# First projections and first maxima of the wide attention moved into the stage of the second experts

## The edit

The state of the first wide units (weights, q, k, v, maxima, their semaphores) moves into a class `WideHeads` that is opened ahead of `block_experts`. `block_experts` loads 256 columns of each of Wq, Wk, Wv beside its own weights and takes 23 steps of the wide attention, one behind each expert of groups t = 4 and later: projections of unit 0, its 16 maxima, its send, projections of unit 1. Units 0 and 1 belong to batch 0, whose `x_chn` is ready by then. From t = 4 on, of the three small PSUM banks two form the buffer of these steps and the third serves the turns. `wide_attention` begins with the scores of unit 0. TensorE waits for the full wide weights at its first projection (of unit 2), VectorE for `bo`, `gamma` and `beta` at the first `rows` step; ScalarE's wait is gone. `mid` is now a part of `x_mid`.

```diff
-def block_experts(core):
+def block_experts(core, after):
...
+    NARROW, early, three_banks = nb, ahead_of(after.first_plan()), None
     for b in range(nb):
         for t in range(HALF * b, HALF * (b + 1)):
+            if t == NARROW:
+                three_banks, plan = plan, []
...
                     plan += late[:1]
                     late = late[1:]
+                    if t >= NARROW:
+                        plan += early[:1]
+                        early = early[1:]
...
+    plan = with_banks(three_banks, 3, LEFT) + [(("narrow",), None, None)] + with_rings(
+        plan, (1, LEFT), (1, {f"next_{kind}": rule for kind, rule in after.released().items()}))
+    side = small_banks[:, 0:2, :]
...
             top.begin_on_sp()
+            after.begin_on_sp()
+            sp.wait_ge(*after.zeroed.at(2))
...
+                elif kind in ("next_project_q", "next_project_k", "next_project_v"):
+                    u, n = args[0], kind[-1]
+                    if new(turn.kept, HALF):
+                        pe.wait_ge(*turn.kept.at(HALF))
+                    if new(after.loaded, 16 * after.N_LOADS):
+                        pe.wait_ge(*after.loaded.at(16 * after.N_LOADS))
+                    after.project_on_pe(n, u, after.first_w[n][:, u * P:(u + 1) * P], side)
+                elif kind == "next_max":
+                    after.max_on_pe(pe, new, *args, side)
+                elif kind == "next_send":
+                    after.send_on_pe(pe, *args, side)
...
+    def first_plan(self):
+
+        return self.project(0) + [("max", 0, t) for t in range(self.TILES)] + [
+            ("send", 0)] + self.project(1)
...
-    plan = project(0) + [("max", 0, t) for t in range(TILES)] + [("send", 0)] + project(1)
+    plan = []
     for u in range(len(units)):
...
         @block.tensor
         def _(pe):
             new = Fresh()
-            pe.wait_ge(*loaded.at(16 * N_LOADS))
-            pe.wait_ge(*ones_set.at(1))
+            pe.wait_ge(*heads.ones_set.at(1))
...
+                    if new(loaded, 16 * N_LOADS):
+                        pe.wait_ge(*loaded.at(16 * N_LOADS))
+                    heads.project_on_pe(n, u, wide_w[n][:, m * P:(m + 1) * P], side)
...
         @block.scalar
         def _(a_):
-            a_.wait_ge(*loaded.at(16 * N_LOADS))
-            a_.wait_ge(*scale_made.at(2))
...
+        core.gates = sbuf("gates", [P, n_batch * NT, E2])
+        wide = WideHeads(core)
+        block_experts(core, wide)
+        wide_attention(core, wide)
+        wide.st.close()
+        entmax_experts(core)
```

More of the change, by code:

```diff
@@ L2990, in block_experts @@
     plan += late
-    plan = with_banks(plan, 3, {"route": lambda: (router.done, 1),
-                                "gate_rows": lambda c: (gate_rows.kept, c + 1),
-                                "turn": lambda c: (turn.kept, c + 1)})
+    assert not early
+    LEFT = {"route": lambda: (router.done, 1), "gate_rows": lambda c: (gate_rows.kept, c + 1),
+            "turn": lambda c: (turn.kept, c + 1)}
+    held = [LEFT[kind](*args) for kind, *args in three_banks if kind in LEFT][-3:]
+    plan = with_banks(three_banks, 3, LEFT) + [(("narrow",), None, None)] + with_rings(
+        plan, (1, LEFT), (1, {f"next_{kind}": rule for kind, rule in after.released().items()}))
+    side = small_banks[:, 0:2, :]
+    plan = [(step, 2 if step[0] == "turn" and n >= len(three_banks) else i, left)
+            for n, (step, i, left) in enumerate(plan)]
     with nc.Block() as block:
@@ L3002, in _ @@
             top.begin_on_sp()
+            after.begin_on_sp()
+            sp.wait_ge(*after.zeroed.at(2))
+            for (kind, *args), i, left in plan:
+                if kind == "next_send":
+                    after.send_on_sp(sp, *args)
         @block.tensor
@@ L3010, in _ @@
                     pe.wait_ge(*left[0].at(left[1]))
-                if kind == "route":
+                if kind == "narrow":
+                    for sem, n in held:
+                        if new(sem, n):
+                            pe.wait_ge(*sem.at(n))
+                elif kind in ("next_project_q", "next_project_k", "next_project_v"):
[9 more added lines that the diff above has]
+                    after.send_on_pe(pe, *args, side)
+                elif kind == "route":
                     router.on_pe(pe, xc, n_tiles, bank)
@@ L3032, in _ @@
         def _(v):
+            new = Fresh()
             for (kind, *args), i, left in plan:
-                if kind == "route":
+                if kind == "narrow":
+                    after.scale_on_dve(v)
+                elif kind == "next_project_q":
+                    after.cast_q_on_dve(v, *args)
+                elif kind == "next_project_v":
+                    after.values_on_dve(v, *args, side)
+                elif kind == "next_max":
+                    after.max_on_dve(v, new, *args, side)
+                elif kind == "next_send":
+                    after.send_on_dve(v, *args, side)
+                elif kind == "route":
                     router.on_dve(v, 0, n_tiles, small_banks[:, i, :], logits[:, :, :])
@@ L3094, in _ @@
             for (kind, *args), i, left in plan:
-                if kind == "route":
+                if kind == "next_project_q":
+                    if new(after.scale_made, 2):
+                        a.wait_ge(*after.scale_made.at(2))
+                    after.project_q_on_act(a, *args, side)
+                elif kind == "next_project_k":
+                    after.project_k_on_act(a, *args, side)
+                elif kind == "route":
                     a.wait_ge(*stepped.at(2))
@@ L3105, in _ @@
                     turn.on_act(a, c, xc[:, c * BANK:(c + 1) * BANK], small_banks[:, i, :])
+        @block.gpsimd
+        def _(pool):
+            after.begin_on_pool()
     st.close()
@@ L3198, with __init__, project, released @@
 PAIRS = H // 2
-def wide_attention(core):
+class WideHeads:
+    SLOTS, TILES, PRODUCTS, N_LOADS = 3, HALF * NT, 12, 8
+    def __init__(self, core):
+        self.st = st = Stage(core, "wide0")
+        self.core, self.inp, self.nc = core, core.inp, core.nc
+        self.units = [(b, m) for b in range(core.n_batch) for m in range(PAIRS)]
+        self.own = [slice(a * WIDE, (a + 1) * WIDE) for a in range(2)]
+        self.first_w = {n: st.sbuf(f"w{n}", [P, 2 * P]) for n in "qkv"}
+        self.bq, self.bk, self.scale = (st.sbuf(n, [P, PAIRS]) for n in ("bq", "bk", "scale"))
+        self.bv = st.sbuf("bv", [P, H * WIDE])
+        self.q = [st.sbuf(f"q{i}", [P, T]) for i in range(self.SLOTS)]
+        self.k = [st.sbuf(f"k{i}", [P, T]) for i in range(self.SLOTS)]
+        self.v_tok = [st.sbuf(f"v_tok{i}", [P, NT, C]) for i in range(self.SLOTS)]
+        self.q_bf, self.k_bf = st.sbuf("q_bf", [P, T], BF16), st.sbuf("k_bf", [P, T], BF16)
+        self.ones_bf = st.sbuf("ones_bf", [P, P], BF16)
+        self.max_rows = [st.sbuf(f"max_rows{i}", [P, T], BF16) for i in range(2)]
+        self.max_parts = st.sbuf("max_parts", [P, 2, NT, HALF])
+        self.neg_max = st.sbuf("neg_max", [P, 2 * NT])
+        self.max_hi, self.max_lo = (st.sbuf(n, [2 * NT, P], BF16) for n in ("max_hi", "max_lo"))
+        (self.loaded, self.scale_made, self.zeroed, self.ones_set, self.projected, self.q_kept, self.k_kept,
+         self.v_kept, self.q_cast, self.k_cast, self.max_scored, self.maxed, self.joined, self.max_turned,
+         self.hi_kept, self.lo_kept, self.row_sent, self.scored, self.weighted) = (
+             st.sem(n) for n in (
+                 "loaded", "scale_made", "zeroed", "ones_set", "projected", "q_kept", "k_kept", "v_kept",
+                 "q_cast", "k_cast", "max_scored", "maxed", "joined", "max_turned", "hi_kept", "lo_kept",
+                 "row_sent", "scored", "weighted"))
+    def project(self, u):
+        return [("project_q", u), ("project_k", u), ("project_v", u)]
+    def first_plan(self):
+        return self.project(0) + [("max", 0, t) for t in range(self.TILES)] + [
+            ("send", 0)] + self.project(1)
+    def released(self):
+        return {"project_q": lambda u: (self.q_kept, u + 1),
+                "project_k": lambda u: (self.k_cast, u + 1),
+                "project_v": lambda u: (self.v_kept, u + 1),
+                "max": lambda u, t: (self.maxed, self.TILES * u + t + 1),
+                "send": lambda u: (self.lo_kept, u + 1)}
+    def two(self, ap):
+        return ap.rearrange("p (h t) -> p h t", h=HALF)
+    def begin_on_sp(self):
+        nc, inp = self.nc, self.inp
+        for n in "qkv":
+            nc.sync.dma_start(self.first_w[n][:, :], inp[f"L3_attn_W{n}_t"][:, 0:2 * P]).then_inc(
+                *self.loaded.up(16))
+        for dst, name in ((self.bq, "bq_c"), (self.bk, "bk_c")):
+            nc.sync.dma_start(dst[:, :], inp[f"L3_attn_{name}"][:, :]).then_inc(*self.loaded.up(16))
+        for a in range(2):
+            nc.sync.dma_start(self.scale[self.own[a], :], inp["L3_attn_adaptive_scale_c"][
```

(150 more changed lines are left out.)

105 lines of the change are left out of this document (17 added, 88 removed).

## What the kernel has to compute

```python
# end of layer 2: experts and two normalisations
h = gelu(einsum('bsd,edf->bsef', x1, W1) + b1)          # E=8, FF=512
y = einsum('bsef,efd->bsed', h, W2) + b2
x = _layernorm(x + _layernorm(x1 + einsum('bse,bsed->bsd', comb, y), g2, be2))
# start of layer 3: wide attention
Q = (x @ Wq.T + bq).reshape(B, N, 16, 64)
K = (x @ Wk.T + bk).reshape(B, N, 16, 64)
V = (x @ Wv.T + bv).reshape(B, N, 16, 64)
scores = einsum('bnhd,bmhd->bhnm', Q, K) * (64 ** -0.5 * adaptive_scale)
w = softmax(scores, axis=-1)
attn = einsum('bhnm,bmhd->bnhd', w, V)
```

## The kernel as it stood

| | before |
|---|---|
| time of the profiled execution | 5956.9 us |
| span of the profiled execution | 5955.1 us |
| TensorE (PE) busy | 5515.6 us (93%) |
| VectorE (DVE) busy | 4035.8 us (68%) |
| ScalarE (ACT) busy | 2747.2 us (46%) |
| GpSimd (POOL) busy | 1089.8 us (18%) |
| granted TensorE clock, whole span | 0.949 |

### One profiled run, no edit

One profiled execution on the slowest core, in us unless ns is written; L12 is line 12 of the kernel. 1 busy time (PEld: TensorE's weight loads), 2 busy tenths in 40 slices (PEclk: granted clock), 3 DMA queues, 4 the chain that ended last, 5 costly groups with the idle time before them and its releaser, 6 DMA issues. The chain is left out here.

```text
span 5955.1 us, 87145 instructions
## 1 busy us (share of the span) xinstructions
PE 5515.6 (93%) x32386; PEld 2785.2 (47%) x32386; DVE 4035.8 (68%) x7079; ACT 2747.2 (46%) x4392; POOL 1089.8 (18%) x731
## 2 busy tenths in 40 slices
PE   6999997789999999999999899979999999997999
PEld 2333333445477777742222377633333433434676
DVE  7888885775677777779989422367777777773412
ACT  4656665222233333357777534334444344442333
POOL 0110100220022232310120000023433333341000
PEclk7999998788999999999999899989999999998999
DMA  4211210001211111111111100000000000001000
GB/s 87 45 31 29 40 20 11 0 0 33 41 29 27 27 32 21 36 21 32 36 36 25 30 1 1 1 23 14 13 12 12 12 12 12 12 15 36 4 4 8
DMA packets 119335, 131.32 MB, mean 22 GB/s; under 512 B 44772, under 2 KB 68116, under 8 KB 118596
## 3 DMA queue, kind: packets, MB, share of 16 engines
q1 hardware_dynamic: 118408, 125.07, 10.1%
q10 hardware_dynamic: 504, 0.69, 0.1%
HBM read 102.29 MB, written 22.07 MB: 21 GB/s over the span
## 5 line engine op out<-in xcount | busy, mean ns | idle before, releaser
L3540 DVE TENSOR_REDUCE wide_max_parts<-wide_p 128x2 f32<-128x1024 f32 x512 | 613.8, 1219 | 133.2 <-PE wide_p L3444 120.8
L732 ACT ACTIVATE attn_w<-l_p 128x512 f32<-128x512 f32 x1024 | 549.3, 597 | 276.1 <-DVE l_p L1176 152.0
L2488 PE MATMUL caus_p<-caus_x_one,big 128*128 128x129 f32 x4608 | 639.8, 286 | 0.0
L583 DVE TENSOR_REDUCE l_max_parts<-l_p 128x2 f32<-128x1024 f32 x512 | 601.8, 1218 | 47.5 <-PE l_p L559 43.1
L2572 ACT ACTIVATE big<-caus_p 128x512 f32<-128x512 f32 (+3 forms) x768 | 345.5, 489 | 573.2 <-PE caus_p L2474 417.7
L583 DVE TENSOR_REDUCE rot_max_parts<-rot_p 128x2 f32<-128x1024 f32 x488 | 574.0, 1218 | 49.8 <-PE rot_p L559 47.5
L2488 PEld LDWEIGHTS caus_p<-caus_x_one,big 128*128 128x128 f32 x4608 | 590.2, 198 | 35.6 <-issue 2.2
L2932 ACT ACTIVATE moe_hidden<-moe_experts,moe_b 128x512 f32<-128x512 f32 x512 | 351.0, 687 | 527.0 <-PE moe_experts L2920 526.9
L3463 PE MATMUL wide_p<-wide_q,wide_k 64*128 64x512 f32 x2048 | 529.2, 595 | 0.0
L3643 ACT ACTIVATE attn_w<-wide_p 128x1024 f32<-128x1024 f32 x342 | 350.1, 1024 | 354.6 <-PE wide_p L3463 351.0
L2942 PEld LDWEIGHTS moe_experts<-big,moe_hidden 128*128 128x128 f32 x4096 | 474.2, 192 | 50.4 <-issue 49.3
(11 more groups left out here) (552 smaller groups left out, 8250.7 us busy)
## 6 DMA issues: line engine op xcount, KB each, us to landing
pair_q_stack<-q_parts SPq DMA_DIRECT2D x576, 32.0 KB
pair_k_stack<-k_parts SPq DMA_DIRECT2D x576, 32.0 KB
wide_inverse<-inverse_rows SPq DMA_DIRECT2D x64, 256.0 KB
l_q_stack<-q_parts SPq DMA_DIRECT2D x279, 32.0 KB
l_k_stack<-k_parts SPq DMA_DIRECT2D x279, 32.0 KB
big<-in_L_ffn_W SPq DMA_DIRECT2D x32, 256.0 KB, 5.9
q_parts<-pair_parts_q SPq DMA_DIRECT2D x8, 768.0 KB, 3.6
k_parts<-pair_parts_k SPq DMA_DIRECT2D x8, 768.0 KB, 3.6
```

The lines of the kernel that those rows point to most:

```text
L583: self.nc.vector.tensor_reduce(self.max_parts[:, 2 * p:2 * p + 2, n, half], pair[:, :, 0:self.width(n, half)], AX.X, ALU.max).then_inc(*se ...
L732: self.nc.scalar.activation(self.exps[t % len(self.exps)], bank, ACT.Exp).then_inc(*self.exped.up())
L2488: mm = nc.tensor.matmul(outs[o % 2][:, nq % 2 * (C + 1):(nq % 2 + 1) * (C + 1)], exps[h % 2][:, kb, nq * P:(nq + 1) * P], x_one[b % 2][:, ...
L3540: nc.vector.tensor_reduce(max_parts[:, :, n, h], side, AX.X, ALU.max).then_inc(*maxed.up())
```

## A guess before measuring

TensorE was taken as the bound between the experts (159.0 of 160 us busy) but not at the border. 45.8 us removed, less 18.5 moved in and 2 for the clock, gave about 25 us gain: 5925 us, range 5915 to 5937.

## On the chip

The kernel needs nearly the same time, 0.3% less.

The changed kernel takes 5934.84 us (median of 10 runs, 5927.74 to 5940.54) against 5953.12 us before (median of 10, 5943.79 to 5959.27): a ratio of 0.997 with a 95% interval of 0.9962 to 0.9979, some 18 us less. Faster, but by less than the 25 us that the balance gave.

A forecast was written before the change was run, and what follows sets the result against it.

The forecast's parts named there:

- the balance: Net gain forecast: 45.8 us off the border, less 18.5 moved in among the experts, less 2 for the clock: about 25 us.
- Removed from the border: Between the last copy into x_chn and the first score: 46.2 us shrink to about 0.4, so 45.8 us go.
- Projections among the experts: Moved Q, K and V products lengthen TensorE's expert stage: 3.6 us for Q and K, 1.8 for V, 10.8 for two units.
- Maxima: Sixteen pairs of products moved among the experts, at 0.25 to 0.39 us each, add 4 to 6 us.
- Waits: TensorE waits among the experts, at the send behind VectorE's additions and where ScalarE's K copies hold up Gelu: 2.5 us allowed.
- Slow start of the scores: At the first scores, which now meet the slow clock start that the first projections met before: costs 2 to 2.5 us.
- The strongest way to the other side: Among the experts, side steps hold TensorE until read and the weights' wait returns: 48 us against 45.8, about 5955; slower 0.03.

## Review

### Why the prediction was right, and where its size was off

**The way and the range were right.** The forecast was 5925 us, in a range of 5915 to 5937, and faster with a chance of 0.92; 5934.84 us was measured, against 5953.12 before. The gain is 18 us where the balance gave 25; the other 3 of the 10 us between forecast and measurement are the base, taken at 5950 and measured at 5953.12. The way was right for the reason given. That the result stayed 2 us inside the range is owed to the range's width: three terms were too small or missing (maxima by 3.3 us against the middle of 4 to 6, waits by 3, the last turns by 0.9), and only about 1 us of errors went the other way.

**The main cause of the outcome.** At the border of the two stages TensorE had stood idle or worked at another engine's pace for 46.2 us between the last copy of the stage's input and the first score: a wait for weights, projections, sixteen maxima at VectorE's pace, a send. The change leaves 0.56 us of it. But the moved work now lies between experts where TensorE is full, and lengthens that stage by 24.2 us; with 0.9 us in the last turns (the transposes that make the next stage's input) and 1.5 us in the first scores, 19.1 us remain. With only the early load of the weights and all computing left at the border, 10.2 us are gained already in that part of the trace (median 5941.59 us against 5950.76 before on the same chip); so more than half of the gain is a wait, free to remove, and all the moved computing nets 8.9.

**Removed from the border, 45.8 us.** Right: 45.7. The scores began 0.56 us after the copy, 0.4 had been put, and the full weights were not waited for in the first unit.

**Projections among the experts, 10.8 us.** Right: Q 1.72, K 1.72, V 1.78 us, 10.4 for two units. With the projections of unit 0 alone among the experts that stage grew by 5.7 us, ScalarE's copies of K included.

**Maxima, 4 to 6 us: this term was mis-sized, 8.3 us.** The step put each pair of products at 0.25 to 0.39 us and took that as the whole price; a pair's record shows 0.39, and no row shown there gives the 0.25. Measured between the starts of the experts' own products a maximum costs 0.52. The record does not hold what the experts' stream loses around it. With every pair made twice an expert grew by 0.21 us, so a pair's columns cost 0.21 and a visit costs 0.31 more, the same for one pair and for two; for sixteen visits that is 5 us. What the 0.31 consist of was not tried; the starts place 0.1 ahead of the pair, 0.1 behind it and 0.1 in the next expert's first products, 3.70 us where 3.60 are usual. The f32 products of the projections paid no such price.

**Waits, 2.5 us: mis-sized, 5.5 us.** The two places were named rightly: the send, and ScalarE's two copies of K, which hold up Gelu. K's cost 0.47 us each time. The send cost 4.5: 2.5 of waiting, since its reduction stood behind the additions of the same expert and behind an addition of the normalisation that fell into the same slot, and 1.7 because TensorE's clock fell right behind that pause (1.00 in it, 0.67 on average in the 5.2 us that followed) and the expert's products there ran in part at the lower level; the transpose itself takes 0.1. That a short pause inside a full stage also costs the clock was not in the sum. With the reduction made one expert earlier both were gone: no idle time, clock 1.00, the expert stage 4.4 us shorter and the whole stretch up to the first weighted sum 3.9, 5928.85 us (median of 4).

**The last turns, 0.9 us, were overlooked.** With one bank left for them, the second of the last two transposes into `x_chn` waits for the copy of the first, at the end of the stage where nothing hides it. The 0.9 us were also there with only the projections of unit 0 moved, and not where the banks were handed out as before.

**Slow start of the scores, 2 to 2.5 us.** It came to 1.5: the granted clock was 0.64 in the first 5.7 us of the scores, where it had been 1.00 before.

**The strongest way to the other side** had each side step hold TensorE until its reader is done. It did not come about: a maximum costs 0.52 us and not the 1.14 of its reduction, since an expert lies between two of them. Only the send behaved in that way. Nor did the weights' wait of 11.5 us return.

### What to carry to other kernels

Before moving work out of a stall into a full stage, split the stall: what is only a wait for a transfer can be removed by an early load, at no cost, and here that was 10.2 of 19.1 us. What is moved pays its full TensorE time in the new place and can pay a price per visit on top (here 0.31 us for bf16 pairs between f32 products, nothing for f32 projections), so it pays best for steps that another engine was pacing; measure the price as the distance between starts of the host's own instructions, not by the records of the guest. And look at where the guest's one serial hand-over falls in the other engines' order: put its producer a slot earlier.

### What the runs showed of the hardware

- A single pause of 2.54 us in a stretch that had been full for over 170 us at a granted clock of 1.00 was followed by 5.2 us at 0.67 on average: the clock was still 1.00 in the pause and 0.50 between about 1 and 3 us behind it. In the kernel with every maximum made twice the same pause was followed by the same slow first products (5.29 us where 3.60 are usual); in the kernel without the pause the clock stayed at 1.00.
- Two bf16 products over 64 rows each, on the two halves of the array, cost together 0.21 us for 512 columns, as much as one such product over 98 rows adds elsewhere in the program, but going from the experts' f32 products to such a pair and back costs another 0.31 us.
- Between single executions the time up to the expert stage differed by 17 us (3356.7 to 3373.3 over the six traces) with the same instructions ahead of it; the expert stage without moved steps repeated to 0.1 us (487.1 in both). Differences of a few us are to be read from the stage, not from the total.
